# The first raw weights, the w1 product and the first two res2 tiles by halves; xw loaded in 128 rows

## The edit

Four things are changed together. The raw weights of the first fold (`raw_w1`: fpw and ffn1) are loaded as four transfers, ffn1 and fpw for each half q of the contracted index, instead of one; `make_w1` and `make_b1` take a half each, and the bias b1 is summed from two parts, so that the order on TensorE is w1(0), b1(0), w1(1), b1(1) with the half as argument. The products for the first tile's t1 stand in the banks `f1_ps`, and b1's parts in a bank of `t1_ps`. For tiles 0 and 1, `res_high` and `res_low` work on one channel half at a time, and `t1_stage` waits for each half. The xw loads of 6-row tiles take 128 rows instead of 120. The warm-up has five products instead of seven. ScalarE copies both halves of w1 ahead of `affine(0)`, and VectorE does `split_w1` and `take_b1` ahead of `res2(0)`.

```diff
@@ -34,7 +34,7 @@
 BANK = 512
 assert sum(TILE_ROWS) == H and ROWS == GROUPS * GROUP and NPX <= BANK
 assert all(r % GROUPS == 0 for r in TILE_ROWS)
-WARM_UP = 7
+WARM_UP = 5
 FF_LAG, LAST_LAG = 4, 5
 
 UNITS = [(t,) for t in range(TILES)]
@@ -48,6 +48,7 @@
 CONV_STEPS = KC * len(TAPS)
 PASSES = [(0, 0), (1, 0), (0, 1)]
 FIRST_LATE = 7
+RES_PARTS = [KC] * 2 + [1] * (TILES - 2)
 ADD_BY_DMA = TILES - 2
 EPS = 1e-5
 BN_STEPS = 4 + KC + 1 + 2 * 3 + 4
@@ -73,6 +74,12 @@
         eng.wait_ge(sem, t * per_tile + more)
 
 
+def wait_res(eng, sem, t, part):
+
+    if exists(t):
+        eng.wait_ge(sem, sum(RES_PARTS[:t]) + part)
+
+
 def wait_slot(eng, sems, t):
 
     if exists(t):
@@ -83,6 +90,10 @@
     f32 = mybir.dt.float32
     f32r = mybir.dt.float32r
     ALU = mybir.AluOpType
+
+
+    xw_rows = xw[0].rearrange("t p e c -> (t p) (e c)")
+
     ACT = mybir.ActivationFunctionType
 
     def rows_of(image, t):
@@ -117,7 +128,7 @@
             return found
 
 
-        xw_sb = sb("xw_sb", [GROUP * HW, XW_SLOTS, GROUPS * 2, C])
+        xw_sb = sb("xw_sb", [128, XW_SLOTS, GROUPS * 2, C])
         x_sb = sb("x_sb", [128, X_SLOTS, KC, NPX])
         xres_sb = sb("xres_sb", [128, 2, KC, NPX])
         res_h = sb("res_h", [128, RES_SLOTS, KC, NPX], f32r)
@@ -151,11 +162,20 @@
         z_ps, t1_ps, f1_ps = banks("z_ps"), banks("t1_ps"), banks("f1_ps")
         out_ps2 = ctx.enter_context(nc.psum_tensor("out_ps", [128, 2, BANK], f32))
         out_ps = [out_ps2[:, c, :] for c in range(2)]
-        b1_ps, b_out_ps = f1_ps[0][:, 0:2 * KE], out_ps[0][:, 0:2 * KC]
+        b_out_ps = out_ps[0][:, 0:2 * KC]
+
+        def b1_part(q):
+            return t1_ps[1][:, q * 2 * KE:(q + 1) * 2 * KE]
+
         p_ps = f1_ps[1][:, :]
 
+        def t1_bank(t, c):
+
+            return f1_ps[c] if t == 0 else t1_ps[c]
+
         vecs_loaded, toep_loaded = sem("vecs_loaded"), sem("toep_loaded")
-        pi_loaded, raw1_loaded, raw2_loaded = sem("pi_loaded"), sem("raw1_loaded"), sem("raw2_loaded")
+        pi_loaded, raw2_loaded = sem("pi_loaded"), sem("raw2_loaded")
+        raw1_loaded = [sem(f"raw1_loaded{q}") for q in range(KC)]
         x_loaded = [sem(f"x_loaded{i}") for i in range(X_SLOTS)]
         xw_loaded = [sem(f"xw_loaded{i}") for i in range(XW_SLOTS)]
         xres_loaded = [sem(f"xres_loaded{i}") for i in range(2)]
@@ -224,13 +244,15 @@
             def load_xw(t):
                 if exists(t):
                     wait_for(sp, z_done, t - XW_SLOTS, KC, KC)
-                    part = TILE_ROWS[t] // GROUPS * HW
-                    sp.dma_start(xw_sb[0:part, t % XW_SLOTS, :, :], xw[0, t, 0:part]) \
-                        .then_inc(xw_loaded[t % XW_SLOTS], 16)
+                    part = 128 if TILE_ROWS[t] == ROWS else TILE_ROWS[t] // GROUPS * HW
+                    at = t * GROUP * HW
+                    sp.dma_start(xw_sb[0:part, t % XW_SLOTS, :, :].rearrange("p e c -> p (e c)"),
+                                 xw_rows[at:at + part]).then_inc(xw_loaded[t % XW_SLOTS], 16)
 
             def load_x(t):
                 if exists(t):
-                    wait_for(sp, res_l_done, t - X_SLOTS, 1, 1)
+                    if exists(t - X_SLOTS):
+                        wait_res(sp, res_l_done, t - X_SLOTS, RES_PARTS[t - X_SLOTS])
                     sp.dma_start(x_sb[:, t % X_SLOTS, :, 0:npx(t)], rows_of(x, t)) \
                         .then_inc(x_loaded[t % X_SLOTS], 16)
 
@@ -250,7 +272,11 @@
                 sp.dma_start(r_pi[:, :, :].rearrange("p k n -> p (k n)"), raw_pi).then_inc(pi_loaded, 16)
 
             def load_raw1():
-                sp.dma_start(raw1, raw_w1).then_inc(raw1_loaded, 16)
+
+                in_fpw, in_ffn1 = views(raw_w1, [(KC, C), (KC, E2)])
+                for q in range(KC):
+                    sp.dma_start(r_ffn1[:, q, :], in_ffn1[:, q, :]).then_inc(raw1_loaded[q], 16)
+                    sp.dma_start(r_fpw[:, q, :], in_fpw[:, q, :]).then_inc(raw1_loaded[q], 16)
 
             def load_raw2():
                 sp.dma_start(raw2, raw_w2).then_inc(raw2_loaded, 16)
@@ -332,20 +358,25 @@
                     return
                 if t == 0:
                     pe.wait_ge(pi_split, 2)
-                wait_for(pe, res_h_done, t, 1, 1)
-                wait_for(pe, res_l_done, t, 1, 1)
+                if t == 1:
+                    pe.wait_ge(b1_taken, 2)
                 for c in range(KC):
-                    wait_for(pe, t1_taken, t - 1, 2 * KC, 2 * c + 2)
-                    mov = [[m[:, t % RES_SLOTS, k, 0:npx(t)] for m in (res_h, res_l)] for k in range(KC)]
-                    products(t1_ps[c][:, 0:npx(t)], [chunk(pi_hl, k, c) for k in range(KC)], mov,
-                             True, True).then_inc(t1_ready, 1)
+                    if t > 1:
+                        wait_for(pe, t1_taken, t - 1, 2 * KC, 2 * c + 2)
+                    for k in range(KC):
+                        if c == 0 and k < RES_PARTS[t]:
+                            wait_res(pe, res_h_done, t, k + 1)
+                            wait_res(pe, res_l_done, t, k + 1)
+                        mov = [m[:, t % RES_SLOTS, k, 0:npx(t)] for m in (res_h, res_l)]
+                        last = products(t1_bank(t, c)[:, 0:npx(t)], [chunk(pi_hl, k, c)], [mov], k == 0, k == KC - 1)
+                    last.then_inc(t1_ready, 1)
 
 
             def w1_stage(t, first, last):
                 if not exists(t):
                     return
                 if t == 0 and first == 0:
-                    pe.wait_ge(b1_taken, 1)
+                    pe.wait_ge(b1_taken, 2)
                     pe.wait_ge(p_copied, 1)
                 wait_for(pe, g1_h_done, t, 1, 1)
                 wait_for(pe, g1_l_done, t, 1, 1)
@@ -401,25 +432,25 @@
                             ins.then_inc(out_ready, 1)
 
 
-            def make_w1(k):
-                pe.wait_ge(raw1_loaded, 16)
-                for q in range(KC):
+            def make_w1(q):
+                pe.wait_ge(raw1_loaded[q], 32)
+                for k in range(KC):
                     last = mm(out_ps[k], r_fpw[:, q, k * 128:(k + 1) * 128], r_ffn1[:, q, :],
-                           start=(q == 0), stop=(q == KC - 1))
-                last.then_inc(w1_made, 1)
-
-            def make_b1():
+                              start=(q == 0), stop=(q == KC - 1))
+                    if q == KC - 1:
+                        last.then_inc(w1_made, 1)
+
+            def make_b1(q):
                 pe.wait_ge(vecs_loaded, 16)
-                pe.wait_ge(raw1_loaded, 16)
                 for o in range(KE):
-                    for q in range(KC):
-                        last = mm(b1_ps[:, 2 * o:2 * o + 1], r_ffn1[:, q, o * 128:(o + 1) * 128], v("fpw_b", q),
-                                  start=(q == 0), stop=(q == KC - 1))
+                    last = mm(b1_part(q)[:, 2 * o:2 * o + 1], r_ffn1[:, q, o * 128:(o + 1) * 128], v("fpw_b", q),
+                              start=True, stop=True)
                 last.then_inc(b1_made, 1)
 
 
             def make_p(k):
                 pe.wait_ge(raw2_loaded, 16)
+                pe.wait_ge(t1_taken, 2 * KC)
                 for q in range(KC):
                     last = mm(p_ps[:, k * C:(k + 1) * C], r_po[:, q, k * 128:(k + 1) * 128], r_post[:, q, :],
                                   start=(q == 0), stop=(q == KC - 1))
@@ -441,8 +472,9 @@
             for _ in range(WARM_UP):
                 mm(t1_ps[0][:, 0:256], zeros[:, 0:128], zeros[:, 0:256], start=True, stop=True)
             make_w1(0)
-            make_b1()
+            make_b1(0)
             make_w1(1)
+            make_b1(1)
             z_stage(0)
             z_stage(1)
             t1_stage(0)
@@ -509,10 +541,12 @@
             def res_high(t):
                 if not exists(t):
                     return
-                wait_for(act, res2_done, t, KC, KC)
                 wait_for(act, out_ready, t - RES_SLOTS, KC, KC)
-                activation(res_h[:, t % RES_SLOTS, :, 0:npx(t)], x_sb[:, t % X_SLOTS, :, 0:npx(t)],
-                           ACT.Copy).then_inc(res_h_done, 1)
+                step = KC // RES_PARTS[t]
+                for k in range(0, KC, step):
+                    wait_for(act, res2_done, t, KC, k + step)
+                    activation(res_h[:, t % RES_SLOTS, k:k + step, 0:npx(t)],
+                               x_sb[:, t % X_SLOTS, k:k + step, 0:npx(t)], ACT.Copy).then_inc(res_h_done, 1)
 
 
             def take_t1(t):
@@ -525,7 +559,7 @@
                 wait_for(act, g1_l_done, t - 4, 1, 1)
                 for k in range(KC):
                     wait_for(act, t1_ready, t, KC, 1 + k)
-                    src = t1_ps[k][:, 0:npx(t)]
+                    src = t1_bank(t, k)[:, 0:npx(t)]
                     activation(t1_rows([t], k), image_rows(src), ACT.Identity,
                                bias=v("pi_b", k)).then_inc(t1_taken, 1)
                     activation(acc([t], k), src, ACT.Identity, bias=bn_col(centre_b, k),
```

(40 more changed lines are left out.)

## The program it belongs to

```python
h = (x - bn_mean[None, :, None, None]) * (bn_gamma * inv)[None, :, None, None] + bn_beta[None, :, None, None]
X = jnp.fft.rfft2(h, norm='ortho')
Y = X * (alpha_real + 1j * alpha_imag)
h = jnp.fft.irfft2(Y, s=(H, W), norm='ortho')
res2 = h
t = conv1x1(h, pi_w, pi_b)
y = jax.nn.gelu(dwconv3(t, dw_w, dw_b), approximate=False)
y = conv1x1(y, fpw_w, fpw_b)
y = jax.nn.gelu(conv1x1(y, ffn1_w, ffn1_b), approximate=False)
y = conv1x1(y, ffn2_w, ffn2_b)
h = conv1x1(y, po_w, po_b) + res2
out = conv1x1(h, post_w, post_b)
return out + res
```

## Baseline

| | |
|---|---|
| time, median of 3 runs | 263.55 us (262.56 to 263.88) |
| the profiled execution: time, span of its slowest core | 262.86 us, 261.1 us |
| TensorE (PE) busy | 254.0 us, 97% of the span |
| VectorE (DVE) busy | 221.2 us, 85% |
| ScalarE (ACT) busy | 175.4 us, 67% |
| chain that ended last: PE / DMA | 93% / 3% |
| granted clock of TensorE, mean of each core | 0.999 to 1.0 |
| moved by DMA, mean | 28.68 MB, 110 GB/s |

### One profiled run, no edit

How to read it: one execution, slowest core, us unless ns; L and a number is a source line. 1 busy time by engine, 2 the same in 40 slices (tenths; PEclk the granted TensorE clock), 3 DMA queues, 4 the chain that set the end, 5 groups by cost and what they waited for, 6 DMA issues and landing times.

```text
span 261.1 us, 3626 instructions; the slowest of 8 cores (258.1 to 261.1 us)
## 1 busy us (share of the span) xinstructions
PE 254.0 (97%) x1310; PEld 222.7 (85%) x1310; DVE 221.2 (85%) x338; ACT 175.4 (67%) x258; POOL 16.1 (6%) x21
## 2 busy tenths in 40 slices
PE   7799999999999999999999999999999999999995
PEld 6478898998888888888988888889888888888895
DVE  0549999999999999979799799797997999978332
ACT  1268988879649668597695685976956585656450
POOL 1000000002010100101001001010010010101000
PEclk9999999999999999999999999999999999999999
DMA  5999953230657372470752705106024042345421
GB/s 146 238 267 267 266 164 105 52 78 8 168 104 198 43 200 62 75 228 0 156 149 38 208 5 79 75 0 151 3 36 114 0 78 77 49 117 114 145 80 50
DMA packets 13980, 28.68 MB, mean 110 GB/s; under 512 B 1107, under 2 KB 11979, under 8 KB 13835
## 3 DMA queue, kind: packets, MB, share of 16 engines
q1 hardware_dynamic: 10420, 22.58, 30.1%
q0 software_dynamic: 3264, 5.74, 14.4%
q10 hardware_dynamic: 279, 0.14, 0.3%
HBM read 21.90 MB, written 6.55 MB: 109 GB/s over the span
## 4 chain that ended last, share of the span: by engine, by line
PE 93%; DMA 3%; DVE 1%; ACT 1%; issue 0%; DVEq 0%
PE out_ps L304 40%; PE f_ps L304 27%; PE t_ps L304 13%; PE z_ps L324 9%; DMA g_sb<-in_raw_w 3%; PE out_ps L407 1%; PE out_ps L434 1%; PE f_ps L424 1%; PE out_ps L384 1%; PE f_ps L416 1%; ACT x_sb L505 1%; DVE w_l L700 0%; DVE res_l L724 0%; ACT res_h L514 0%; DVE x_sb L718 0%
## 5 line engine op out<-in xcount | busy, mean ns | idle before, releaser
L751 DVE SCALAR_TENSOR_TENSOR acc_sb<-t_sb,vecs,acc_sb 128x480 f32<-128x480 f32 (+1 forms) x224 | 139.6, 686 | 0.2 <-ACT acc_sb L531 0.2
L557 ACT ACTIVATE g_sb<-f_ps,b 128x480 f32<-128x480 f32 (+1 forms) x56 | 35.7, 639 | 37.3 <-PE f_ps L304 37.2
L765 DVE TENSOR_TENSOR g_l<-g_sb,g_h 128x960 fp32r<-128x960 f32 (+1 forms) x28 | 31.0, 1108 | 18.2 <-ACT g_h L561 18.2
L304 PE MATMUL f_ps<-g_h,w_h 128*128 128x480 f32 (+1 forms) x112 | 42.4, 378 | 0.2
L304 PE MATMUL f_ps<-g_h,w_l 128*128 128x480 f32 (+1 forms) x112 | 41.4, 370 | 0.0
L304 PE MATMUL out_ps<-g_l,w_h 128*128 128x480 f32 (+1 forms) x112 | 41.4, 369 | 0.0
L304 PE MATMUL out_ps<-g_h,w_l 128*128 128x480 f32 (+1 forms) x112 | 41.3, 369 | 0.0
L304 PE MATMUL f_ps<-g_l,w_h 128*128 128x480 f32 (+1 forms) x112 | 41.3, 369 | 0.0
L304 PE MATMUL out_ps<-g_h,w_h 128*128 128x480 f32 (+1 forms) x112 | 41.2, 368 | 0.0
L324 PEld LDWEIGHTS z_ps<-toep_sb,xw_sb 120*128 120x128 f32 (+1 forms) x224 | 27.3, 192 | 1.3 <-issue 0.5
L571 ACT ACTIVATE xres_sb<-out_ps,b_out 128x480 f32<-128x480 f32 (+1 forms) x24 | 15.5, 651 | 18.7 <-PE out_ps L304 18.7
(11 more groups left out here) (69 smaller groups left out, 349.8 us busy)
## 6 DMA issues: line engine op xcount, KB each, us to landing
xw_sb<-in_xw SPq DMA_DIRECT2D x12, 480.0 KB, 5.9
x_sb<-in_x SPq DMA_DIRECT2D x12, 480.0 KB, 6.1
out<-xres_sb SPq DMA_DIRECT2D x12, 480.0 KB, 2.7
xres_sb<-in_x POOLq DMA_DIRECT2D x11, 480.0 KB, 5.6
t_sb<-in_raw_w SPq DMA_DIRECT2D x1, 1024.0 KB, 16.4
g_sb<-in_raw_w SPq DMA_DIRECT2D x1, 768.0 KB, 8.2
xw_sb<-in_xw SPq DMA_DIRECT2D x2, 320.0 KB, 6.5
x_sb<-in_x SPq DMA_DIRECT2D x2, 320.0 KB, 7.6
```

The lines of the kernel that those rows point to most:

```text
L304: ins = mm(dst, stat[i][a], mov[i][b], start=(first and i == 0 and p == 0), stop=(last and i == n - 1 and p == len(PASSES) - 1))
L557: activation(g2_sb[:, c, 0:npx(t)], f1_ps[c % 2][:, 0:npx(t)], ACT.Gelu, bias=b1[:, c:c + 1]).then_inc(gelu2_done, 1)
L751: stt(a, t1_rows(tiles, k, dh, dw), tap_w(dh, dw, k), a, ALU.mult, ALU.add) \
L765: tt(g2_l[:, two, 0:npx(t)], g2_sb[:, two, 0:npx(t)], g2_h[:, two, 0:npx(t)].bitcast(f32), ALU.subtract).then_inc(g2_l_done, 1)
```

## Expected

Loads and a chain through all engines were taken to set the pace in the first 33 us, then TensorE; a 2.6 us start-up gain, cut by raw_w2 to 1.5 to 1.9, gave 263.55 - 1.7 = 261.9 us, range 260.5 to 263.3.

## Timing with the edit

About level: a run takes 0.39% less time than it did.

The changed kernel took 262.27 us (median of 13 runs, 261.84 to 262.39) against 263.02 us before (13 runs); the ratio is 0.9961 with a 95% interval of 0.9942 to 0.9980, a gain of 0.4%, or 1.0 us (the medians by themselves differ by 0.75 us). In the profiled execution the slowest core's span went from 261.1 to 260.4 us.

What follows compares the result with a forecast made beforehand.

Steps and rivals of the forecast that it cites:

- The outcome held likeliest: Whole kernel: faster by over 0.5%, chance 0.57, against 0.37 for within 0.5% and 0.06 for slower.
- What TensorE gains at the start reaches the end: TensorE, busy 139.84 of the 140 us from 60 to 200, passes its start-up gain to the end nearly whole.
- After the first half TensorE waits for the vectors until 9.19 us: Start-up: the q=0 matmuls run around 7 to 9 us, then make_b1(0) needs the vectors, arriving at 9.19.
- The first t1 product starts at 16.5 to 16.8 us: Start-up, first tile: TensorE is free at 16.4, res2 ready near 16.5 to 16.8; start about 1.9 us early.
- The two missing warm-up products only clear room for the early half: Very start of TensorE's work: two fewer warm-up products only make room for the early half; no size given.
- raw_w2, the second set of raw weights, arrives at 22.9 to 23.3 us and cuts the gain to 1.5 to 1.9 us: Before make_p, begun at 24.80 before: raw_w2 there at 22.9 to 23.3 us, gain cut from 2.6 to 1.5-1.9.
- The halves of res2 bring the first t1 product forward: Tiles 0 and 1: res2 ready near 16.5 to 16.8 us, and the 0.57 us idle for res_l shortened too.
- VectorE doesn't cap the gain: VectorE's taps, after take_t1(0), begin about 1.7 us early, so VectorE doesn't cap the gain further.

## Afterwards

### Why the prediction held the time although several of its terms missed

The main cause of the measured 0.4% is a start-up that got shorter on the slowest cores, of which a fall of TensorE's clock gave about half back. With the first raw weights in one transfer again (and seven warm-up products) the kernel took as long as before the change, 1.0005 times; so the transfer by halves carries the gain. With the clock held up by two filler products the changed kernel took 0.9911 times the time of before instead of 0.9961: the fall costs 1.3 us of a possible 2.3. New ahead of the fall was an idle stretch of 0.74 us on TensorE, because VectorE, in its new order, came late to `res2(0)`; no run varied that order alone.

The forecast was 261.9 us, a gain of 1.7; measured were 262.27 and a gain of 1.0. The time lies within the range, but partly by luck, because misses cancelled: two arrivals were put too late, and the clock was left out. The outcome held likeliest, faster by over 0.5%, is not the one measured (0.4%).

- *What TensorE gains at the start reaches the end.* Right. On the slowest core w1_stage(0), the first main stage behind the start-up, moved from 32.05 to 31.38 us, by 0.67, and the span from 261.1 to 260.4, by 0.7.
- *After the first half TensorE waits for the vectors until 9.19 us.* Wrong, and the first step to fail. The vectors came at 4.47 us on that core, and the w1 product began at 5.75. Their arrival was taken as given from the trace of before, but it hung on the transfer that the change split: before it, the vectors landed 0.2 us after the whole of the first raw weights, at 9.19 against 8.96. With one transfer put back they came 0.2 to 0.3 us after the whole of the weights on each of the seven cores that waited for them.
- *The first t1 product starts at 16.5 to 16.8 us.* Wrong on both kinds of core. It started at 17.6 on the slowest core, and at 15.1 on a core with full clock. The sum had TensorE's durations as they were; from 14 to past 20 us they were about doubled (the second tile's Fourier product z(1): 3.74 us instead of 2.02).
- *The two missing warm-up products only clear room for the early half.* Wrong, and the costliest step. The forecast had no term for the clock, and none for the new order on VectorE, which opened the idle stretch of 0.74 us ahead of z(1) within which the clock fell. With seven products the changed kernel took 0.9924 times the time of before, so this edit of one number cost 0.4%. The better kernel is the change without it.
- *raw_w2, the second set of raw weights, arrives at 22.9 to 23.3 us and cuts the gain to 1.5 to 1.9 us.* Wrong. It was issued at 6.68 and took 12.5 us, so it was there at 19.2. The wider xw rows were counted as 64 KB of cost, where they raised the rate of all transfers: 311 to 325 GB/s per core from 10 to 20 us, and 245 to 283 with 120 rows, both with seven warm-up products. They are worth about 0.4% (0.9924 and 0.9963 times the time of before). On the full-clock cores make_p, the product that needs it, began near 21 us (20.86 on core 5), so raw_w2 capped nothing.
- *The halves of res2 bring the first t1 product forward.* They do only where the clock is full: w1_stage(0) at 29.16 instead of 29.82 us there. With res2 in one piece the time was the same within the intervals (0.9970 and 0.9961), as the cores with the low clock set it.
- *VectorE doesn't cap the gain.* Right for the slowest core, whose w1_stage(0) starts without a wait. On the full-clock cores TensorE waits 0.38 us for VectorE's `g_l` just before it, so VectorE is the next limit there.

By the Trainium skill, page "DMA: Bandwidth & Descriptors", section "Why a DMA increments its semaphore by 16 and not by 1", a transfer is spread over the largest number of engines up to 16 that divides the slowest dimension of both its sides, so 15 for 120 rows and 16 for 128. The direction agrees with the two runs, but 15 of 16 engines would make 6% of the rate by themselves, an estimate from that page, and the median of the eight cores fell from 320 to 271 GB/s, by 15%. The busy share of the engines didn't fall with the rate (1.00 to 1.04 with 120 rows, 0.97 to 1.01 with 128), so they took longer for the same bytes; no run here shows why.

### What to carry to other kernels

When a change shortens a warm-up or opens a small gap in TensorE's early work, look at the granted clock of every core, not only at the busy share: the slowest core sets the time, and a few filler products in a gap that is idle anyway cost nothing that could be measured here. Look for such a gap on the other engines: work moved ahead on VectorE, to be done early, made TensorE wait for what it had got in time before. An arrival read from the old trace holds only as long as what lies ahead of it in the queues stays the same; small loads that everything needs, such as the vectors here, may be waiting for a large one beside them. A load's shape can be worth more than its bytes: 7% more bytes in 128 rows were faster than 120 rows.

### What the runs showed of the hardware

The clock fell within an idle stretch of only 0.74 us on some cores and not on others with the same idle stretch at nearly the same time. In one and the same execution it was 0.50 on core 0 from 13.5 to 20.3 us, on core 7 from 13.8 to 20.6, on core 2 from 14.1 to 17.5 and on core 6 from 14.3 to 17.7, and on the other four it stayed at 1.00. It fell 0.2 to 0.6 us after TensorE had gone idle. With res2 of the first tiles in one piece, one core fell near 14.5 us, 1.1 us after an idle stretch of 1.24 us had ended. Which cores it hit changed from one execution to the next. With two more products at the very start the long falls were gone, with two in the gap all of them. The four that fell are those whose stretch began last (13.3 to 13.8 us, the others 12.6 to 13.2) and whose first matmul of the w1 product took longest (1.04 to 1.06 us, the others 0.68 to 0.92). With two products more at the start the stretch began later still (up to 14.6 us) and no core fell, so its time alone doesn't decide; why one core falls and another doesn't is left open.

The vectors, 23 KB issued by ScalarE, took 8.4 us to land beside one transfer of 768 KB issued by SyncE, and 3.7 us beside the same bytes in four transfers, with 1 and 2 KB a row instead of 6 KB (core 7). The eight cores first used them at 6.39 to 9.19 us before and at 3.96 to 5.04 us after. With one transfer put back they took 8.0 us on its slowest core. By the Trainium skill, page "DMA: Bandwidth & Descriptors", section "Issuing engines are not separate DMA queues", transfers of all issuing engines interleave on the same 16 DMA engines. The trace fits that; that the length of the rows ahead is what delays the short ones is argued from these numbers, and no run varied it alone.
